# Attention scores on 64-row halves of TensorE, one head and all queries a unit; four score banks, one bank for value products, one for jobs

### Which function is being tuned?

```python
# block 0 (16 heads of 64 channels), modulation coefficients from cond
attn_in = adaln(x, cond);   x = attn(attn_in, attn_in, rope=True) @ wo + bo + x        # stage sa0
cross_in = adaln(x, cond);  x = attn(cross_in, ln(context), rope=True) @ wo + bo + x   # stage ca0, 120 context rows
x = gelu(adaln(x, cond) @ ff_w1 + ff_b1) @ ff_w2 + ff_b2 + x                           # stage ff0, 256 -> 1024 -> 256
# block 1 (16 heads of 16 channels)
x = x + attn(mod(ln(x))) @ W_proj + b_proj                                             # stage sa1
x = x + attn(mod(ln(x)), text_embed @ W_ctx + b_ctx) @ W_out + b_out                   # stage ca1, 120 context rows
x = x + gelu_tanh(mod(ln(x)) @ W_fc1 + b_fc1) @ W_fc2 + b_fc2                          # stage ff1
# attn: softmax(q k^T / sqrt(DH)) v for each head
```

### What does the change do?

A unit of self-attention is now one head by all 256 queries, and one of cross-attention two heads by all queries. S contracts over 64 rows: units come in pairs, one on rows 0 to 63 and one on rows 64 to 127, whose matmuls alternate. Keys are stored without zeros where a head has 64 channels, and in four masked copies where it has 16. There are four score banks instead of two. `ps_o` and `ps_j` have one bank instead of two, so a job waits until the one before it has been read. A pair's S, T and E stand in the even steps. OT turns the two query tiles of one 128-row piece of channels, and WO goes by such pieces.

```diff
-        return [(what, n - lag) for what, lag in (("S", 0), ("T", 2), ("E", 0), ("AV", 4)) if 0 <= n - lag < self.U]
+        out = [(what, n - lag + e) for what, lag in (("S", 0), ("T", 2), ("E", 0)) for e in (0, 1)
+               if n % 2 == 0 and 0 <= n - lag < self.U]
+        return out + [("AV", n - 4)] * (0 <= n - 4 < self.U)
...
-        kbd = [sb(f"kbd{k}", [P, H, N]) for k in (0, 1)]
+        kbd = [sb(f"kbd{k}", [P, 8, N]) for k in (0, 1)]
...
-        ps_s = [bank("ps_s0"), bank("ps_s1")]
+        ps_s = [bank(f"ps_s{k}") for k in range(4)]
         ps_t = [bank("ps_t0"), bank("ps_t1")]
-        ps_o = [bank("ps_o0"), bank("ps_o1")]
-        ps_j = [bank("ps_j0"), bank("ps_j1")]
+        ps_o = bank("ps_o")
+        ps_j = bank("ps_j")
...
                 j, self.at = self.at, self.at + 1
-                return j % 2, self.i * (self.per_turn // 2) + j // 2, self.i * self.per_turn + j + 1
+                return self.i * self.per_turn + j, self.i * self.per_turn + j + 1
...
-                            pe.wait_ge(pj_free[k_], before + 1)
+                            pe.wait_ge(pj_free, before + 1)
...
-                            if j >= 2:
-                                pe.wait_ge(st.p_ready, B * st.U + j - 1)
...
-                            step = min(st.HU, st.TH)
-                            for h in range(h0, h0 + st.HU, step):
-                                c = (h - h0) * st.NK
-                                last = te.matmul(ps_s[j % 2][:, c:c + step * st.NK],
-                                                 qT[t.par][:, h // st.TH, tt * P:(tt + 1) * P],
-                                                 kv[:, h:h + step, :], start=True, stop=True)
-                            last.then_inc(st.s_ready, 1)
+                            for blk in range(st.HU):
+                                hh, tt = blk // TT, blk % TT
+                                for e in (0, 1):
+                                    if blk == 0 and j >= 4:
+                                        pe.wait_ge(st.p_ready, B * st.U + j - 3 + e)
...
+                                    m, w, _h = st.block(j + e, hh)
+                                    r = slice(64 * e, 64 * e + 64)
+                                    last = te.matmul(ps_s[(j + e) % 4][:, blk * st.NK:(blk + 1) * st.NK],
+                                                     qT[t.par][r, m, tt * P:(tt + 1) * P], kv[r, w, m, :],
+                                                     start=True, stop=True)
+                                    if blk == st.HU - 1:
+                                        last.then_inc(st.s_ready, 1)
...
-                                if n >= 2:
-                                    pe.wait_ge(st.o_ready, B * st.NO + n - 1)
+                                if n >= 1:
+                                    pe.wait_ge(st.o_ready, B * st.NO + n)
...
-                            for tt in range(TT):
+                            for kt in range(kt_n):
                                 if st.att:
-                                    pe.wait_ge(st.oT_done, B * st.NO + st.NO - TT + tt + 1)
-                                for kt in range(kt_n):
-                                    if not st.att and tt == 0 and kt % 2 == 0:
-                                        pe.wait_ge(st.g_ready, B * 4 + kt // 2 + 1)
+                                    pe.wait_ge(st.oT_done, B * st.NO + kt + 1)
+                                elif kt % 2 == 0:
+                                    pe.wait_ge(st.g_ready, B * 4 + kt // 2 + 1)
+                                for tt in range(TT):
```

More of the change, by code:

```diff
@@ L76, in __init__ @@
             self.U = self.NG * TT * self.UI
+            self.NM = 64 // DH
+            self.hu = self.HU // TT
+            self.split = self.hu > self.NM
             self.NO = self.NG * TT
@@ L117, in __init__, with block, product_blocks, turned_free @@
             self.g_ready = sem("g_ready")
+    def block(self, j, hh):
+        x = j // 2 * self.hu + hh
+        m, w = x // self.NM, x % self.NM
+        return m, w, self.NM * (j % 2) + w
+    def product_blocks(self, j):
+        if self.split:
+            return [(j - j % 2 + e, j % 2) for e in (0, 1)]
+        return [(j, hh) for hh in range(self.hu)]
+    def turned_free(self, j):
+        return j - j % 2 + 2 if self.split else j + 1
     def stats(self, whose):
@@ L278, in build @@
         headmask = sb("headmask", [P, 8])
+        halfmask = sb("halfmask", [P, 4])
         halfpow = sb("halfpow", [P, 2])
@@ L311, in build @@
         t1 = [sb(f"t1_{k}", [P, 2 * N]) for k in (0, 1)]
-        negmax = [sb(f"negmax{k}", [P, 4]) for k in (0, 1)]
+        negmax = [sb(f"negmax{k}", [P, 4]) for k in range(4)]
         prob = [sb(f"prob{k}", [P, 512]) for k in (0, 1)]
@@ L353, in build @@
         pj_ready = sem("pj_ready")
-        pj_free = [sem(f"pj_free{k}") for k in (0, 1)]
-        mod_w = {name: kbd[name == "W_ada"][:, :, :].rearrange("p h n -> p (h n)") for name, *_ in weights["mod"]}
+        pj_free = sem("pj_free")
+        mod_w = kbd[0][:, :, :].rearrange("p h n -> p (h n)")
+        ada_w = [t[1][:, :, :].rearrange("p h n -> p (h n)")[:, 0:6 * D] for t in (kbd, qT)]
         def wview(st, name):
@@ L366, in kview @@
         def kview(t):
+            st = t.st
             flat = kbd[t.par][:, :, :].rearrange("p h n -> p (h n)")
-            return flat[:, 0:H * t.st.NK].rearrange("p (h n) -> p h n", h=H)
+            return flat[:, 0:st.NM * st.M * st.NK].rearrange("p (w m n) -> p w m n", w=st.NM, m=st.M)
         class Batch:
@@ L434, in _ @@
             for name, k, n, at, src in weights["mod"]:
-                sp.dma_start(mod_w[name][:, at:at + k * n].rearrange("p (k n) -> p k n", k=k),
-                             src.rearrange("(k p) n -> p k n", p=P)).then_inc(mod_w_in[name == "W_ada"], 16)
+                if name == "W_ada":
+                    for kt in range(k):
+                        sp.dma_start(ada_w[kt], src[kt * P:(kt + 1) * P, :]).then_inc(mod_w_in[1], 16)
+                else:
+                    sp.dma_start(mod_w[:, at:at + k * n].rearrange("p (k n) -> p k n", k=k),
+                                 src.rearrange("(k p) n -> p k n", p=P)).then_inc(mod_w_in[0], 16)
             def load_x(t, b):
@@ L502, in _ @@
             pool.wait_ge(ident_step, 6)
+            g.tensor_tensor(halfmask[:, :], headmask[:, 0:4], headmask[:, 4:8], ALU.add).then_inc(ident_step, 1)
+            pool.wait_ge(ident_step, 7)
             def blank(st, par):
                 t = Batch(st, 0, par)
-                g.memset(kbd[par][:, :, :], 0.0)
                 for kt in range(st.KT):
@@ L567, in finish_qk @@
                     else:
[L568 to L572, removed]
+                        g.tensor_tensor(kv[:, 0, m:m + 2, :], view(t1[j % 2]), view(sh[j % 2]), ALU.add)\
+                            .then_inc(st.qk_out, 1)
                         pool.wait_ge(st.qk_out, B * st.NQK + j + 1)
@@ L653, in run @@
                         if what in JOBS:
-                            k, before, count = jobs.slot()
-                            ps = ps_j[k]
+                            _before, count = jobs.slot()
+                            ps = ps_j
                             pv = ps[:, :].rearrange("p (m n) -> p m n", m=2)
@@ L786, in modulation @@
                     at = bias_at[c]
-                    last = v.tensor_scalar(modsb[:, c, :], ps_j[bank][:, n * NB:(n + 1) * NB], colsb[:, at:at + 1],
+                    last = v.tensor_scalar(modsb[:, c, :], (ps_j, ps_o)[bank][:, n * NB:(n + 1) * NB], colsb[:, at:at + 1],
                                            1.0 if c in gains else 0.0, ALU.add, ALU.add)
@@ L790, in modulation @@
                 dve.wait_ge(mod_step, 4 + bank)
-                dve.sem_inc(pj_free[bank], 1)
+                if bank == 0:
+                    dve.sem_inc(pj_free, 1)
                 for s in coefs:
@@ L811, in _ @@
             dve.wait_ge(param_in, 64)
-            dve.wait_ge(ident_step, 6)
+            dve.wait_ge(ident_step, 7)
             def norm(t):
@@ L976, in run @@
                             dve.wait_ge(y_ready, t.G + 1)
-                            dve.sem_inc(pj_free[k], 1)
+                            dve.sem_inc(pj_free, 1)
             walk(dve, run, lambda st: None)
@@ L991, in _ @@
                     last.then_inc(mod_mm, 1)
-                    pe.wait_ge(mod_w_in[1], 16)
-                w = mod_w[name][:, at:at + k_ * n_].rearrange("p (k n) -> p k n", k=k_)
+                    pe.wait_ge(mod_w_in[1], 16 * KD)
+                    w = ada_w
+                else:
+                    flat = mod_w[:, at:at + k_ * n_].rearrange("p (k n) -> p k n", k=k_)
+                    w = [flat[:, k, :] for k in range(KD)]
                 src = silub if name == "W_ada" else condsb
@@ L997, in _ @@
                         at_ = (tile - 8 if name == "W_ada" else tile) * NB
```

(65 more changed lines are left out.)

66 lines of the change are left out of this document (25 added, 41 removed).

### Where does the old version spend its time?

One profiled execution on the slowest core, in us unless ns is written; L12 is line 12 of the kernel. 1 busy time (PEld: TensorE's weight loads), 2 busy tenths in 40 slices (PEclk: granted clock), 3 DMA queues, 4 the chain that ended last, 5 costly groups with the idle time before them and its releaser, 6 DMA issues.

```text
span 1706.0 us, 36598 instructions
## 1 busy us (share of the span) xinstructions
PE 1417.3 (83%) x12608; PEld 1044.0 (61%) x12608; DVE 1101.5 (65%) x2376; ACT 888.3 (52%) x2175; POOL 584.8 (34%) x559
## 2 busy tenths in 40 slices
PE   4599899899688887887877897888898987787788
PEld 4366667666456665665656775666665665555677
DVE  3587687678668666657756444676667765656553
ACT  1155454454445443434434554666666666666564
POOL 2663365246235543434432114322222331212121
PEclk9899999999989988988978998999999999998899
DMA  6300000000200100000010211000000011001110
GB/s 183 33 26 14 15 1 14 15 14 1 65 14 16 40 16 16 15 9 6 15 38 13 63 37 38 25 14 19 18 12 21 16 41 30 15 29 38 38 38 31
DMA packets 51713, 46.93 MB, mean 28 GB/s; under 512 B 15297, under 2 KB 49153, under 8 KB 51585
## 3 DMA queue, kind: packets, MB, share of 16 engines
q1 hardware_dynamic: 42272, 30.93, 6.3%
q10 hardware_dynamic: 9312, 14.36, 3.1%
HBM read 32.61 MB, written 12.66 MB: 27 GB/s over the span
## 4 chain that ended last, share of the span: by engine, by line
PE 30%; DVE 29%; issue 20%; ACT 14%; POOL 3%; DMA 2%; ACTq 1%; DVEq 1%; SPq 0%; POOLq 0%
PE ps_j L1163 12%; PE ps_j L1012 6%; PE ps_s L1098 6%; DVE negmax L947 5%; ACT prob L726 4%; DVE sh L914 4%; DVE probT L953 4%; DVE t L912 3%; PE ps_t L1110 3%; ACT t L749 2%; DVE oT L887 2%; ACT probT L735 1%; PE ps_o L1134 1%; DVE stats L819 1%; DVE xhat L833 1%
## 5 line engine op out<-in xcount | busy, mean ns | idle before, releaser
L726 ACT ACTIVATE prob<-ps_s,negmax 128x256 f32<-128x256 f32 (+1 forms) x1024 | 357.7, 419 | 271.5 <-DVE negmax L947 270.8
L1098 PE MATMUL ps_s<-kbd,qT 128*128 128x512 f32 (+2 forms) x896 | 427.1, 571 | 28.8 <-ACT prob L726 14.6
L735 ACT ACTIVATE probT<-ps_t 128x512 f16<-128x512 f32 (+1 forms) x384 | 229.9, 599 | 311.9 <-PE ps_t L1110 305.8
L1012 PE MATMUL ps_j<-hT,wsplit 128*128 128x256 f16 x2208 | 279.5, 283 | 70.3 <-DVE hT L873 33.2
L947 DVE TENSOR_REDUCE negmax<-ps_s 128x2 f32<-128x512 f32 (+1 forms) x384 | 258.7, 674 | 88.8 <-PE ps_s L1098 61.1
L1110 PEld LDWEIGHTS ps_t<-ident,prob 128*128 128x128 f32 (+1 forms) x1536 | 195.7, 143 | 178.3 <-issue 163.7
L953 DVE SCALAR_TENSOR_TENSOR probT<-ps_t,probT 128x512 f16<-128x512 f32 (+1 forms) x384 | 262.7, 684 | 42.5 <-ACT probT L735 40.9
L1012 PEld LDWEIGHTS ps_j<-hT,wsplit 128*128 128x128 f16 x2208 | 218.6, 101 | 114.2 <-DVEq L917 40.4
L1163 PE MATMUL ps_j<-wsplit,oT 128*128 128x256 f16 x1728 | 231.6, 298 | 29.4 <-ACTq L753 13.9
L1110 PE MATMUL ps_t<-ident,prob 128*128 128x128 f32 (+1 forms) x1536 | 236.4, 278 | 3.2 <-ACT prob L726 3.2
L538 POOL TENSOR_TENSOR xb<-xt,rowsb 128x512 f32<-128x512 f32 x48 | 65.5, 1364 | 482.4 <-DVE xhat L833 293.1
(11 more groups left out here) (98 smaller groups left out, 1454.3 us busy)
## 6 DMA issues: line engine op xcount, KB each, us to landing
x_after_sa<-yt SPq DMA_DIRECT2D x16, 256.0 KB, 2.2
xt<-x_after_sa SPq DMA_DIRECT2D x16, 256.0 KB, 2.7
x_after_ca<-yt SPq DMA_DIRECT2D x16, 256.0 KB, 2.2
xt<-x_after_ca SPq DMA_DIRECT2D x16, 256.0 KB, 2.7
wload<-in_L_xcond_sa_wkv ACTq DMA_DIRECT2D x4, 512.0 KB, 7.4
xt<-in_x SPq DMA_DIRECT2D x8, 256.0 KB, 2.7
x_after_ff<-yt SPq DMA_DIRECT2D x8, 256.0 KB, 2.2
xt<-x_after_ff SPq DMA_DIRECT2D x8, 256.0 KB, 2.6
```

Source lines behind the costliest of these rows:

```text
L726: last = a.activation(prob[j % 2][:, c], ps_s[j % 2][:, c], ACT.Exp, bias=negmax[j % 2][:, hh:hh + 1])
L735: a.activation(probT[j % 4][0:st.KP, HI, :], ps_t[j % 2][0:st.KP, :], ACT.Copy, scale=P_SCALE).then_inc(st.pt_hi, 1)
L1012: last = te.matmul(ps_out, lhsT(a_, k, r), rhs(b_, k, r), start=(n == 0), stop=(n == len(todo) - 1))
L1098: last = te.matmul(ps_s[j % 2][:, c:c + step * st.NK], qT[t.par][:, h // st.TH, tt * P:(tt + 1) * P], kv[:, h:h + step, :], start=True, st ...
```

### How fast was the old version?

| | |
|---|---|
| time, median of 3 runs | 1709.64 us (1709.09 to 1711.18) |
| the profiled execution: span | 1706.0 us |
| TensorE matmul busy (PE) | 1417.3 us, 83% |
| VectorE busy (DVE) | 1101.5 us, 65% |
| ScalarE busy (ACT) | 888.3 us, 52% |
| GpSimd busy (POOL) | 584.8 us, 34% |
| chain that ended last | PE 30%, DVE 29%, issue 20%, ACT 14% |
| loads of the next stage's input begin (first x_after_sa, x_after_ca, x_after_ff) | 434.9, 864.1, 1024.5 us |

### What happened to the run time?

New time over old: 1.2675, so slower.

The changed kernel takes 2168.21 us (2165.48 to 2170.00, 4 runs) against 1709.37 us before: 1.2675 times as long, 95% interval 1.2655 to 1.2695, or 459 us more. The forecast was 1795 us, with a range up to 1870 us.

The account below looks back on a forecast made before the run. TensorE was taken to bound self-attention and to run job after job in feed-forward. 1710 - 70 (row halves) + 96 (feed-forward) + 56 (ca0) + 8 (ca1) = 1800 us; predicted 1795 us, range 1690 to 1870 us.

Parts of the forecast that it names:

- Feed-forward: Feed-forward batches: with one job bank TensorE idles after F1, turned input and WO, 6 us on each of 16 batches, 96 us.
- Attention's jobs: Cross-attention: without the second job bank, 7 us more a batch in ca0, 56 us, and 8 us in ca1.
- Row halves: Self-attention scores: halves side by side save some 140 us, about 70 kept, mostly in sa1; nothing counted in cross-attention.
- The fast case: Four score banks free attention: self stages keep 140 us, cross wins 60; 1606 us at best, near 1680; faster: chance 0.24.

### Why was the prediction wrong?

The main cause of the slower kernel is that the jobs (projections, turned inputs and outputs, feed-forward quarters) share one PSUM bank. With that part alone made in the kernel before, it took 2080.6 us against 1712.1 us: 368 us, where the whole change cost 459 us. With two job banks put back into the changed kernel, and two score banks instead of four, it took 1787.3 us. TensorE's waits for a job bank to be read rose from 141 to 539 us with the change, and fell to 146 us when it had two again. The forecast had the direction and this cause, but priced the single bank at 160 us, and too low in attention above all.

**Feed-forward: 96 us forecast, right in mechanism.** The forecast had TensorE idle after each F1 job, the turned input and WO, 6 us a batch more. Measured: ff0 and ff1 together 113 us more in the changed kernel, and 112 us more with the single job bank alone. In one batch of the changed kernel the gaps are 0.92 + 3 x 0.98 + 1.05 + 1.33 = 6.2 us, where before there was one of 0.82 us. Most of what the batch took longer beyond that is the clock: WO's 48 matmuls take 7.08 us instead of 5.41 us. The windows of that batch show it (F1 and the turned input, then WO; columns are us, busy us of PE, weight loads, VectorE, ScalarE and GpSimd with the number of instructions in brackets, then the granted clock), followed by WO in a batch of the kernel before and the window of it.

```profile
1319.88:1331.81 11.93, 6.58 (x52) 4.79 (x53) 4.50 (x11) 6.96 (x15) 2.17 (x3) 1.00 0.15 44
1331.81:1338.89 7.08, 7.08 (x48) 5.40 (x48) 0.69 (x1) 0.57 (x1) 0.00 (x0) 0.76 0.00 0
```

```profile
992.49 5.41 PE L1163 MATMUL ps_j<-wsplit,oT 128*128 128x256 f16 x48 [0.82 <-ACTq L753]
```

```profile
992.49:997.74 5.25, 5.25 (x49) 4.70 (x50) 1.40 (x3) 3.38 (x5) 0.00 (x0) 1.00 0.00 0
```

After a stretch in which TensorE was busy 6.58 of 11.93 us the granted clock averaged 0.76 of 2.4 GHz, that is, part of WO ran at the lower level of 1.2 GHz; before, the clock was 1.00 in both parts of a batch. The Trainium skill, "TensorE: Matmul & The Clock Gate", part 1, describes a gate that sets TensorE's clock to full or half rate by how busy the engine has been recently. The trace agrees: 1.00 after unbroken work, a mean of 0.76 after the broken stretch.

**Attention's jobs: 64 us forecast, the step that failed most.** The forecast gave ca0 56 us and ca1 8 us for the single bank and sa0 nothing, on the ground that two or three jobs stand in one step of ca0; for leaving sa0 out it gave no reason. With the single bank alone sa0 lost 113 us, ca0 102 us, ca1 23 us and sa1 14 us. So attention lost 252 us to the bank where 64 us were forecast. The row of TensorE's waits on which the forecast rested its price for ca0 (44.9 us in the kernel before, for VectorE's read of query and key banks) belongs to sa0 with 28.9 us and to ca0 with only 16.0 us. All waits for a job bank together were 44 us in sa0 and 67 us in ca0, so sa0 had to be priced as well.

In sa0 one step with a query or key job and a turned output is enough. In the turns read from the trace VectorE's two reads of the job's bank take 0.69 + 0.72 us and start as soon as the job's matmuls end. TensorE's list has nothing between that job and the turned output, which waits 1.56 us with the single bank alone. In the changed kernel a second wait comes with each such turn of two jobs, 1.29 + 1.49 of 8.83 us in all. The forecast looked for steps full of jobs; what sets the loss here is how much of TensorE's other work lies between a job and the next one, against the time of the reads.

**Row halves: 70 us gain forecast; halving the score time was worth about 12 us in the old order.** The forecast had the score matmuls save 140 us in self-attention and kept half of that at the end, most of it in sa1. With half the scores left out of the kernel before, it became only 12 us faster (an interval of 9 to 17 us), sa1 6.7 us. With row halves and pairs on the old banks sa1 took 361.7 us, against 354.6 us with pairs alone, and sa0 556.9 against 579.0 us: what gain there is from the halves in these two kernels stands in sa0. The score product itself did shrink nearly as forecast, a pair of units in 1.13 us where one took 1.10 us, and in cross-attention, where the forecast counted nothing, its busy time fell from 140.9 to 103.3 us. With half the scores left out, TensorE waited 37 us instead of 15 us for the exponentials, which wait for the row maxima that VectorE takes, and 179 us instead of 141 us for a job bank to be read. The Trainium skill, "TensorEngine Tiling (Array Packing)", performance considerations, warns that tiling speeds up TensorE but not the reading of PSUM. The traces agree: VectorE's maximum over one unit's scores took 0.67 us on average before and after. The high busy share of TensorE (83%) hid this: the engine was fullest, but the loop score, maximum, exponential, transpose, copy and the bank reads ended last nearly as often, as the 29% of VectorE in the chain of waits beside TensorE's 30% had said.

**Pairs of units: not in the forecast's sum.** Scores, transposes and exponentials of two units stand in the even steps, and odd steps hold only jobs and value products. With that order alone the kernel before took 75 us more (1784.8 us), and with one job bank as well 567 us more, 124 us above the two singly. In an odd step only 0.5 us of value products can run before the bank is read: with pairs and one job bank, sa0 has two waits of 1.20 and 1.57 us for every two jobs, where it has one of 1.56 us with the single bank alone. Row halves need the pair, and with two score banks the pair cost more than they brought. What a pair costs with four score banks and two job banks was not tried.

**The fast case.** The forecast's way to a faster end had both self stages keeping their whole share. Row halves and pairs with every bank as before took 1754 and 1773 us, 42 and 60 us more than before, so without the loss of the job bank, but also without the four score banks, they did not pay. Against the kernel before, 368 us for the single job bank, 75 us for the pairs, 124 us more for both at once, and 108 us given back by the rest (2276 us with one job bank and pairs, less the 2168 us of the changed kernel) make 459 us. The split of those 108 us between row halves, four score banks and the smaller parts stays open; 47 of them are in sa1, where with pairs and two score banks the scores waited 30.5 us for exponentials and in the changed kernel not at all.

### What carries over to other kernels?

Here a second PSUM bank for small matmul jobs was worth 368 us: without it TensorE waited for the read of a bank each time two jobs followed each other with nothing long between them. So price a bank that is to be given away by following every job, its read and the next job, in all stages, before pricing what the bank is given to. Before shortening an engine's largest item, leave half of it out and time that: here half the scores were worth 12 of 1710 us, although TensorE was 83% busy. Grouping work by two took away the cover that single steps gave each other, so the new order and the lost buffer together cost 567 us, more than the 443 us of the two singly.

### What did the runs show of the hardware?

Two float32 matmuls on rows 0 to 63 and 64 to 127 that write to different banks run side by side: eight of 256 columns, the scores of two units, took 1.13 us. On all rows one unit took 1.10 us and two units one after the other 1.96 us, as in this row of the kernel before with pairs alone:

```profile
241.47 1.96 PE L1100 MATMUL ps_s<-kbd,qT 128*128 128x512 f32 x4
```

With 120 columns the gain is smaller, as the windows over four batches of ca0 show for the instructions that touch the score banks (kernel before, then the changed one; the first figure after the length is TensorE's busy time, the second the weight loads'):

```profile
665.62:862.51 196.89, 35.50 (x130) 22.68 (x129) 20.78 (x32) 35.71 (x128) 0.87 0.05 13
```

```profile
867.19:1140.74 273.55, 26.18 (x260) 22.36 (x260) 19.56 (x32) 33.98 (x128) 0.74 0.03 9
```

Here 35.5 us became 26.2 us, with as much time in weight loads as before, at a clock that fell from 0.87 to 0.74. The clock takes back part of what shorter work saves: with half the scores left out, TensorE's busy time less that of the scores was 1037.5 us instead of 990.2 us, for an unchanged number of other matmuls, while the mean granted clock of the whole run went from 0.939 to 0.902. In the profiled runs it was 0.914 with pairs alone and 0.889 with row halves as well.
